# A position-dependent 3x3 filter layer issued in another order, with two of its sums done by accumulating DMAs

### What is the reference?

```python
def _ddf_mul(x, cf, sf):
    B, C, H, W = x.shape
    xp = jnp.pad(x, ((0, 0), (0, 0), (PAD, PAD), (PAD, PAD)))
    out = jnp.zeros_like(x)
    for t in range(K * K):
        u, v = (t // K, t % K)
        patch = xp[:, :, u:u + H, v:v + W]
        out = out + patch * cf[:, :, t, None, None] * sf[:, t:t + 1, :, :]
    return out
...
out = _ddfpack(x, Ws, bs, W1, b1, W2, b2, std_ch)
out = jnp.where(out >= 0, out, NEG_SLOPE * out)
out = jax.lax.conv_general_dilated(out, Wc, window_strides=(1, 1), padding='SAME', dimension_numbers=('NCHW', 'OIHW', 'NCHW'))
out = out + bc[None, :, None, None]
return x + out * RES_SCALE
```

### What was edited?

Of the eight sums of a step, two become DMAs that GpSimd issues and that add one tile of products onto another in SBUF (`DMA_PAIRS`: tap 1 onto tap 0, tap 3 onto tap 2). VectorE makes one sum (tap 5 onto tap 4) instead of two, GpSimd five instead of six. GpSimd finishes the sums of a step within the next one. TensorE issues the spreads and convolution taps of the first six taps in pairs, and turns the next step's weights ahead of the last convolution tap instead of behind it. The small filter operations of VectorE and one of ScalarE stand elsewhere in the step. There are still four residual slots. The buffers in `work` are laid out anew for this, and it grows from 15840 to 16000 columns.

```diff
@@ -67,10 +67,11 @@
 SF_HI, SF_MID, SF_LO = slice(0, 3), slice(3, 5), slice(5, 6)
 CF_HI, CF_MID, CF_LO = slice(1, 6, 2), slice(2, 5, 2), slice(0, 1)
-CHAIN = (6, 7, 8)
-NPOOL = 6
-POOL_STEPS = 6
-FREED_AT = {1: 1, 2: 5, 3: 2, 4: 3, 5: 4}
+DMA_PAIRS = ((0, 1), (2, 3))
+CHAIN = (4, 5)
+POOL_TAPS = (6, 8, 7)
+POOL_STEPS = 5
+FREED_AT = {0: 1, 2: 2, 6: 3, 8: 4, 7: 5}
 RSLOTS = 4
@@ -175,18 +176,17 @@
 
         at = 0
-        cc_parts = carve(TAPS * MID).rearrange("p (t m) -> p t m", t=TAPS)
         resid = carve(RSLOTS * 1024).rearrange("p (n s f) -> p n s f", n=RSLOTS, s=2)
-        prod0 = carve(2 * 1024).rearrange("p (n f) -> p n f", n=2)
-        prod = carve((NPOOL - 1) * 1024).rearrange("p (n f) -> p n f", n=NPOOL - 1)
-        sumb = carve(1024)
+        total = carve(2 * 1024).rearrange("p (n f) -> p n f", n=2)
+        prod = {t: carve(1024) for t in (0, 1, 2, 3) + POOL_TAPS}
         sf_st = carve(2 * 512)[0:FROWS, :].bitcast(BF16).rearrange("p (n f) -> p n f", n=2)
         f4 = carve(512)
         fq = carve(16 * FR)
-        fsum, fsd, frec = carve(32), carve(32), carve(32)
+        fsum, fsd, frec = (l0c[:, 32 * j:32 * j + 32] for j in range(3))
         f_parts = carve(16 * FROWS // 2).bitcast(BF16).rearrange("p (j g v) -> p j g v", j=16, g=PRODS)
-        cf_parts = carve(FROWS // 2).bitcast(BF16).rearrange("p (g s t) -> p g s t", g=PRODS, s=2)
-        cf_res = carve(TAPS)
+        cc_parts = prod[8][:, 0:TAPS * MID].rearrange("p (t m) -> p t m", t=TAPS)
+        cf_parts = prod[8][:, 128:128 + FROWS // 2].bitcast(BF16).rearrange("p (g s t) -> p g s t", g=PRODS, s=2)
+        cf_res = prod[8][:, 256:256 + TAPS]
 
@@ -238,6 +238,7 @@
             sem(n) for n in ("spread_ready", "prod_done", "chain_done", "pool_done", "y_done", "y_edge"))
         conv_ready, out_done = sem("conv_ready"), sem("out_done")
+        added = [sem(f"added{k}") for k in range(len(DMA_PAIRS))]
         resid_in = [sem(f"resid_in{j}") for j in range(RSLOTS)]
@@ -507,8 +508,8 @@
                 if u >= 2:
                     before, tap = divmod(u - 2, TAPS)
-                    if tap in CHAIN[1:]:
-                        pe.wait_ge(chain_done, 2 * before + tap - CHAIN[0])
+                    if tap == CHAIN[1]:
+                        pe.wait_ge(chain_done, before + 1)
                     else:
@@ -534,6 +535,12 @@
                     mm.then_inc(conv_ready, 1)
 
+            def conv_taps(b, *taps):
+
+                if b >= 0:
+                    for t in taps:
+                        conv_tap(b, t)
+
             pe.wait_ge(mlp_in, 16)
@@ -570,17 +577,29 @@
             pe.wait_ge(sel_cf_done, 1)
             for i in range(NS):
-                for t in range(TAPS):
-                    spread_filter(i, t)
-                    if i >= LAG:
-                        conv_tap(i - LAG, t)
-                    if i % 2 == 0 and i // 2 + 1 < NF:
-                        if t == 0:
-                            filters(i // 2 + 1)
-                        if t == 2:
-                            turn_filters(i // 2 + 1)
-                    if t == TAPS - 1 and i + 1 < NS:
-                        turn_split(i + 1)
+                b, f = i - LAG, i // 2 + 1
+                opens = i % 2 == 0 and f < NF
+                if opens:
+                    filters(f)
+                spread_filter(i, 0)
+                spread_filter(i, 1)
+                conv_taps(b, 0, 1)
+                spread_filter(i, 2)
+                spread_filter(i, 3)
+                conv_taps(b, 2, 3)
+                spread_filter(i, 4)
+                spread_filter(i, 5)
+                conv_taps(b, 4, 5)
+                if opens:
+                    turn_filters(f)
+                spread_filter(i, 6)
+                conv_taps(b, 6)
+                spread_filter(i, 7)
+                conv_taps(b, 7)
+                spread_filter(i, 8)
+                if i + 1 < NS:
+                    turn_split(i + 1)
+                conv_taps(b, 8)
             for b in range(NS - LAG, NB):
@@ -699,7 +718,7 @@
                     act.wait_ge(resid_in[i % RSLOTS], 64 * (i // RSLOTS + 1))
                 n = rows_of(i)
-                summed = prod0[:, i % 2, 0:256 * n].rearrange("p (r w) -> p r w", w=W)
+                summed = total[:, i % 2, 0:256 * n].rearrange("p (r w) -> p r w", w=W)
                 for s in range(2):
@@ -761,12 +780,11 @@
                 if more and not even:
                     filt_split(f)
+                    filt_split_mid(f)
                 if i:
...
                 if more and even:
                     filt_square(f)
-                if more and not even:
-                    filt_split_mid(f)
                 if i < len(NORM["act"]):
@@ -997,15 +1015,15 @@
                 u, n = TAPS * i + t, 256 * rows_of(i)
                 dve.wait_ge(spread_ready, u + 1)
-                if t == 0 and i >= 2:
+                if t == CHAIN[0] and i >= 2:
                     dve.wait_ge(y_done, i - 1)
                 if t in FREED_AT and i:
                     dve.wait_ge(pool_done, POOL_STEPS * (i - 1) + FREED_AT[t])
-                if t == CHAIN[0] and i:
-                    dve.wait_ge(pool_done, POOL_STEPS * i)
+                for k, (_, addend) in enumerate(DMA_PAIRS):
+                    if t == addend and i:
+                        dve.wait_ge(added[k], 16 * i)
                 spread = spread_ps[u % 2][:, 0:n]
-                dst = prod0[:, i % 2, 0:n] if t == 0 else prod[:, t - 1, 0:n] if t < NPOOL \
-                    else sumb[:, 0:n] if t == CHAIN[0] else spread
+                dst = total[:, i % 2, 0:n] if t == CHAIN[0] else spread if t in CHAIN else prod[t][:, 0:n]
                 dy, dx = t // 3, t % 3
@@ -1015,10 +1033,8 @@
                 u, n = TAPS * i + t, 256 * rows_of(i)
                 dve.wait_ge(prod_done, u + 1)
-                if t == CHAIN[2]:
-                    dve.wait_ge(chain_done, 2 * i + 1)
-                dve.tensor_tensor(sumb[:, 0:n], spread_ps[u % 2][:, 0:n], sumb[:, 0:n], ALU.add)\
-                   .then_inc(chain_done, 1)
+                a = total[:, i % 2, 0:n]
+                dve.tensor_tensor(a, spread_ps[u % 2][:, 0:n], a, ALU.add).then_inc(chain_done, 1)
 
@@ -1161,24 +1177,28 @@
                 for row in step_rows(i):
                     wait_normalised(dve, row)
-                for t in range(TAPS):
-                    tap(i, t)
-                    if more and even:
-                        if t == 4:
-                            square_sum(f)
-                        if t == 6:
-                            filter_reciprocal(f)
-                        if t == 7:
-                            filter_normalise(f)
-                    if more and not even:
-                        if t == 2:
-                            split_residue(f)
-                        if t == 4:
-                            split_last(f)
-                add(i, CHAIN[1])
+                tap(i, 0)
+                tap(i, 1)
+                tap(i, 2)
+                if more and not even:
+                    split_residue(f)
+                tap(i, 3)
+                if more and not even:
+                    split_last(f)
+                tap(i, 4)
+                tap(i, 5)
+                add(i, 5)
+                tap(i, 6)
+                tap(i, 7)
+                if more and even:
+                    square_sum(f)
+                tap(i, 8)
+                if more and even:
+                    filter_reciprocal(f)
                 if i >= LAG:
                     final(i - LAG)
-                add(i, CHAIN[2])
+                if more and even:
+                    filter_normalise(f)
             for b in range(NS - LAG, NB):
@@ -1237,31 +1257,29 @@
                             tap_argument(n + 1, k)
 
-            def sum_step(i, o):
-
-                n, done = 256 * rows_of(i), POOL_STEPS * i
-                a, p = prod0[:, i % 2, 0:n], [None] + [prod[:, t, 0:n] for t in range(NPOOL - 1)]
-                if o == 0:
-                    pool.wait_ge(prod_done, TAPS * i + 2)
-                    pool.tensor_tensor(a, a, p[1], ALU.add).then_inc(pool_done, 1)
-                if o == 1:
-                    pool.wait_ge(prod_done, TAPS * i + 4)
-                    pool.tensor_tensor(p[2], p[2], p[3], ALU.add).then_inc(pool_done, 1)
-                if o == 2:
-                    pool.wait_ge(prod_done, TAPS * i + 5)
-                    pool.wait_ge(pool_done, done + 1)
-                    pool.tensor_tensor(a, a, p[4], ALU.add).then_inc(pool_done, 1)
-                if o == 3:
-                    pool.wait_ge(prod_done, TAPS * i + 6)
-                    pool.wait_ge(pool_done, done + 2)
-                    pool.tensor_tensor(p[2], p[2], p[5], ALU.add).then_inc(pool_done, 1)
-                if o == 4:
-                    pool.wait_ge(pool_done, done + 4)
-                    pool.tensor_tensor(a, a, p[2], ALU.add).then_inc(pool_done, 1)
```

(46 more changed lines are left out.)

### What did one profiled run look like?

One profiled execution on the slowest core, in us unless ns is written; L12 is line 12 of the kernel. 1 busy time (PEld: TensorE's weight loads), 2 busy tenths in 40 slices (PEclk: granted clock), 3 DMA queues, 4 the chain that ended last, 5 costly groups with the idle time before them and its releaser, 6 DMA issues.

```text
span 995.7 us, 18474 instructions; the slowest of 8 cores (989.1 to 995.7 us)
## 1 busy us (share of the span) xinstructions
PE 828.8 (83%) x7234; PEld 397.6 (40%) x7234; DVE 836.6 (84%) x1115; ACT 433.1 (43%) x873; POOL 744.7 (75%) x416
## 2 busy tenths in 40 slices
PE   4787888888778876467989898989898989989896
PEld 4676777777667765121222222222222222222222
DVE  3699888988988887598889989888988898889971
ACT  0667777877777786233232222323232223121210
POOL 2357877877877786298888788878888797888770
PEclk9788888988988899557999999999999999999999
DMA  8423333333331120400122222223231313222212
GB/s 202 154 87 88 96 89 88 97 91 107 118 98 45 45 56 24 95 0 1 43 70 59 64 64 64 65 50 78 46 82 43 83 45 75 53 69 59 64 43 64
DMA packets 36896, 71.31 MB, mean 72 GB/s; under 512 B 4701, under 2 KB 21598, under 8 KB 34890
## 3 DMA queue, kind: packets, MB, share of 16 engines
q1 hardware_dynamic: 36522, 69.87, 26.9%
q10 hardware_dynamic: 288, 0.27, 0.1%
HBM read 36.31 MB, written 16.78 MB: 53 GB/s over the span
## 4 chain that ended last, share of the span: by engine, by line
PE 53%; DVE 34%; issue 8%; ACT 2%; DMA 1%; POOL 1%; SPq 0%; DVEq 0%; POOLq 0%; ACTq 0%
PE bank L531 25%; PE bank L515 13%; DVE bank L1011 6%; PE bank L448 5%; PE bank L392 4%; DVE work L1027 4%; DVE work L1020 4%; DVE work L859 3%; DVE work L837 2%; PE bank L479 2%; DVE work L822 2%; DVE work L868 2%; DMA image<-in_x 1%; DVE work L796 1%; DVE work L1011 1%
## 5 line engine op out<-in xcount | busy, mean ns | idle before, releaser
L1011 DVE TENSOR_TENSOR work<-bank,image 128x1024 f32<-128x1024 f32 (+1 forms) x231 | 276.4, 1205 | 56.0 <-PE bank L515 55.9
L531 PE MATMUL bank<-image,l1c 64*64 64x512 f32 x2304 | 313.0, 618 | 12.5 <-DVE work L1027 12.5
L515 PE MATMUL bank<-work,sel_sf 108*128 108x512 bf16 x585 | 186.4, 401 | 47.4 <-ACT work L694 32.5
L448 PE MATMUL bank<-work 128*64 128x128 f32 (+1 forms) x2304 | 163.5, 295 | 24.5 <-ACT work L629 23.5
L629 ACT ACTIVATE work<-work 128x1024 f32<-128x1024 f32 x128 | 134.5, 1051 | 70.4 <-DVE work L859 68.7
L448 PEld LDWEIGHTS bank<-work 128*64 128x64 f32 x2304 | 136.9, 155 | 39.0 <-ACT work L629 28.9
L515 PEld LDWEIGHTS bank<-work,sel_sf 108*128 108x128 bf16 x585 | 35.5, 98 | 257.3 <-issue 165.1
L694 ACT ACTIVATE work<-bank 108x1024 bf16<-108x1024 bf16 (+1 forms) x33 | 33.4, 1012 | 208.9 <-PE bank L498 208.9
L1264 POOL TENSOR_TENSOR work<-work 128x1024 f32<-128x1024 f32 (+1 forms) x33 | 77.0, 2332 | 56.6 <-DVE work L1020 56.1
L859 DVE TENSOR_TENSOR work<-l0c,bank 128x1024 f32<-128x1024 f32 x83 | 99.3, 1201 | 22.4 <-PE bank L448 21.7
L531 PEld LDWEIGHTS bank<-image,l1c 64*64 64x64 f32 x2304 | 61.8, 132 | 139.2 <-issue 110.8
(11 more groups left out here) (121 smaller groups left out, 1071.0 us busy)
## 6 DMA issues: line engine op xcount, KB each, us to landing
work<-image SPq DMA_DIRECT2D x128, 128.0 KB, 2.4
out<-work SPq DMA_DIRECT2D x64, 256.0 KB, 3.3
image<-in_x SPq DMA_DIRECT2D x14, 1024.0 KB, 5.8
work<-in_xt SPq DMA_DIRECT2D x51, 256.0 KB, 3.5
work<-in_xt SPq DMA_DIRECT2D x17, 288.0 KB, 3.8
image<-in_x SPq DMA_DIRECT2D x4, 256.0 KB, 6.7
work<-in_x SPq DMA_DIRECT2D x1, 1024.0 KB, 7.4
l1c<-in_l_const SPq DMA_DIRECT2D x1, 571.5 KB
```

Of the source, the lines that this page charges most:

```text
L448: mm = pe.matmul(low_ps[m % 2][C * s:C * s + C, out_lo:out_hi], xt_sb[:, NG * q + j, s, :], moving[s][:, lo:hi], start=(j == 0), stop=(j = ...
L515: mm = pe.matmul(spread_ps[u % 2][:, 512 * k:512 * k + 512], sel_sf_sb[:, t, :], sf_st[:, i % 2, 512 * k:512 * k + 512], start=True, stop= ...
L531: mm = pe.matmul(conv_ps[C * h:C * h + C, s, :], wconv_sb[C * s:C * s + C, t, :], E[C * s:C * s + C, r0:r0 + 2, dx:dx + W], start=(t == 0) ...
L1011: dve.tensor_tensor(dst.rearrange("p (r w) -> p r w", w=W), spread.rearrange("p (r w) -> p r w", w=W), E[:, r0:r0 + rows_of(i), dx:dx + W] ...
```

### How fast was the old version?

| | before |
|---|---|
| time, median of 3 runs | 998.27 us (997.21 to 998.66) |
| profiled execution, its time / its span on the slowest core | 997.56 us / 995.7 us |
| busy: PE / DVE / POOL / ACT | 828.8 / 836.6 / 744.7 / 433.1 us |
| chain that ended last | PE 53%, DVE 34%, issue 8%, ACT 2% |
| DMA moved | 71.31 MB, mean 72 GB/s |

### What was expected?

TensorE was taken to pace layer 1's step: 0.7 us from pairs and 1.12 us from the earlier turn, less 0.4 us of returning waits, give 1.4 us in 30 steps, 43 us; forecast 955 us, range 940 to 985.

### Did it help?

Run time went down by 5.8%.

The changed kernel takes 940.75 us (median), against 998.46 us for the kernel before on the same chip: a ratio of 0.9421, 95% interval 0.9402 to 0.9439. That is 57.7 us faster. One of its four runs took 1012.27 us, with four cores at a lower granted clock, and the ratio leaves it out. The profiled execution has a span of 939.4 us on its slowest core.

The account below looks back on a forecast made before the run.

Parts of the forecast that it names:

- TensorE paces the step, VectorE follows: Layer 1: TensorE sets the 16.28 us step; VectorE's products idle 56.0 us behind the spreads, 1.7 us in each of 33 steps.
- The order brings 1.4 us a step, and the removed sum buys little by itself: Layer 1: TensorE's new order saves 1.4 us in each of 30 steps; VectorE's dropped sum, about 1.2 us, gains little alone.
- Three pairs save 0.7 us a step: TensorE, first six taps: pairing spreads and convolution taps avoids changes of kind, estimated 0.24 us each, 0.7 us for three pairs.
- The turn ahead of the last tap hides 1.12 us a step: TensorE, step end: turning weights before the last convolution tap hides its 1.12 us wait for ScalarE's copy.
- 0.4 us a step come back as waits on the residual sum: Layer 1 step: some 0.4 us of the saving is lost again to waits on VectorE's residual sum.
- The length of a step: Layer 1: a step takes 16.28 us, one L1264 to the next, and 14.9 us after the change.
- GpSimd and the DMAs: GpSimd: five sums, 11.8 us, leave 3.1 us for two issues, each under 1.5 us; accumulating DMAs land in 5 us.

### Why was the prediction right, and where its sum was not?

The prediction was 955 us, range 940 to 985; the measured 940.75 us lies 0.75 us inside its lower bound, and the kernel is faster, as forecast. The gain was put at 43 us and was 57.7 us. That the time fell inside the range owes something to luck, as the condition that decides the outcome (below) was not in the sum.

**The main cause.** The gain is TensorE's: its order now leaves it almost no idle time, 97% busy instead of 91% in the middle of layer 1, with fewer changes between spreads and convolution taps. An undisturbed step went from 16.96 to 14.82 us. That order only pays because VectorE's one remaining sum stands in the middle of the step and frees both pairs of PSUM banks before the next step starts. With the new order and the old sums (VectorE's two at the end of the step) the kernel took 1010.9 us, slower than before (996.6 us on that chip): the first two spreads of a step waited 1.07 and 1.81 us for those sums. With the new sums and the old order it took 986.2 us. With the new order, the DMAs and two VectorE sums in mid-step it took 957.7 us. So the place of the sums is worth about 53 us under the new order, 12 us of it through the clock, and their number 17 us. The 53 us are the place by argument: that kernel also had the DMAs and fewer GpSimd sums, though GpSimd paced neither.

**"TensorE paces the step, VectorE follows": right.** Taking away VectorE's sum and giving two to DMAs saved only 10.4 us under the old order. A load of 1.2 us removed in 33 steps would have been 40 us if VectorE had paced it.

**"The order brings 1.4 us a step, and the removed sum buys little by itself": the step that failed.** Each clause was near the truth under one condition, and the condition was missing. The order alone brought nothing (17.00 us a step instead of 16.96) and then lost 12 us more in steps at a lower clock. The kernel before held a sign: the second VectorE sum stood behind the residual sum, so the second pair of banks came free last of all, and a paired order asks for it a whole convolution tap earlier. The prediction counted the removed sum as 1.2 us of VectorE's time and gave no price to the banks that it held.

**"Three pairs save 0.7 us a step": about right.** The prediction took 0.24 us for the changes of kind and called it a third of 0.67 us, which is 0.22. A pair takes 2.85 us instead of 3.11, three make 0.78 us. With the pairs undone an undisturbed step was 0.89 us longer, and the kernel took 958.6 us, 17.8 us over the changed one. Part of it is no change of kind: without pairs the first convolution tap also waits 0.62 us for the residual sum in every second step.

**"The turn ahead of the last tap hides 1.12 us a step": too large.** With the turn put back alone, an undisturbed step was 0.47 us longer, and the kernel took 947.3 us, 6.5 us over the changed one. Where filter matmuls follow the turn they cover the copy anyway. In the other steps the changed kernel still waits for it: between 500 and 900 us TensorE waited 26.8 us for ScalarE's copy of the turned weights before, 11.4 us now, and 14.8 us with the turn put back. An earlier turn does not bring the copy forward as far, as ScalarE can still stand in the leaky ReLU, which waits for GpSimd's last sum (rows below).

**"0.4 us a step come back as waits on the residual sum": they did not.** TensorE waited 7.6 us for it between 500 and 900 us before, in 24 waits, and 0.4 us in the changed kernel, as a second spread now stands ahead of the first convolution tap. The term had the wrong sign and made the forecast gain too small.

**How the terms add up.** With pairs, turn and filter matmuls all as before the change (and the new sums) the kernel took 986.2 us, 45.4 us over the changed one, while undoing the pairs, the turn and the place of the filter matmuls singly costs 17.8 + 6.5 + 3.3 = 27.6 us. In undisturbed steps they nearly add: 0.89 + 0.47 + 0.25 = 1.61 us singly, against 16.60 - 14.82 = 1.78 us with all three undone. Most of the gap is the changed kernel's longer steps, which lose 7.0 us in 28 steps; with one of the three undone the loss was 0, 0.5 and 2.3 us, so each single comparison leaves part of it out.

**The length of a step: mis-sized.** 16.28 us was read off one step; every second one takes 17.64 us, as the filters come in it. The mean gain was 489.8 - 435.9 = 53.9 us in 29 steps, 1.86 us in each instead of 1.4. The forecast step of 14.9 us is close to the measured 14.82 by luck: it starts from the shorter of two steps and takes off too little.

**GpSimd and the DMAs: the bounds held, the landing was put too low.** The prediction allowed an issue 1.5 us and took 5 us to landing, 8 us being the danger. These rows of the changed kernel's timeline show the issues:

```profile
693.74 2.36 POOL L1282 TENSOR_TENSOR work<-work 128x1024 f32<-128x1024 f32 x1
696.04 0.86 POOL L1265 DMA_DIRECT2D work<-work  x1
696.65 2.65 POOL L1282 TENSOR_TENSOR work<-work 128x1024 f32<-128x1024 f32 x1
698.96 1.18 POOL L1265 DMA_DIRECT2D work<-work  x1
699.56 2.97 POOL L1282 TENSOR_TENSOR work<-work 128x1024 f32<-128x1024 f32 x1
```

The issues overlap the sums on both sides. From the first row to the end of the last it is 702.53 - 693.74 = 8.79 us, and three undisturbed sums last 3 x 2.36 = 7.08 us, so the two issues cost GpSimd 1.7 us, 0.9 us each. Five sums and two issues make 13.5 us of a step of 14.8 us. The landing took 6.4 us, and GpSimd spent the rest waiting for it, 30 times and 35.3 us in all between 500 and 900 us.

Most of the 7.0 us in longer steps begins with GpSimd being late. Between 500 and 900 us VectorE waited 5.6 us for it on that core, against no such wait before, and ScalarE's leaky ReLU 208.8 us instead of 53.5 us. In five steps VectorE waited 0.49 to 1.58 us for GpSimd's last sum, and these steps were 0.4 to 1.6 us too long, 4.0 us together. The longest of them:

```profile
551.83 1.06 ACT L726 ACTIVATE image<-work 128x1024 f32<-128x1024 f32 x1 [11.78 <-POOL work L1282]
...
551.90 1.23 DVE L1029 TENSOR_TENSOR work<-bank,image 128x1024 f32<-128x1024 f32 x1 [1.58 <-POOL work L1282]
...
555.75 1.48 PE L516 MATMUL bank<-work,sel_sf 108*128 108x512 bf16 x4 [2.29 <-ACT work L713]
```

GpSimd's last sum holds up the product and the leaky ReLU, the copy stands behind the leaky ReLU, and TensorE waits 2.29 us for the copy; the step is 1.6 us too long. Behind that wait the granted clock was 0.72 between 555 and 561 us, an estimated 6 x 0.28 = 1.7 us, and the next step was 1.75 us too long. What makes GpSimd late in some steps and not in others, the landing of the DMAs or something else, no run separates.

### What carries over to other kernels?

When an order of issue asks for buffers earlier, look at who frees them last; an order and the placement of the consumer's last operations are one change, and either alone can be worth nothing or less. Price terms one by one by the length of an undisturbed step, and not only by the time: a second limit that only the fastest kernel meets hides part of each. Read the length of a repeated step over a whole period of the pattern (here two steps), not from one.

### What did the runs show of the hardware?

- An accumulating DMA within SBUF of 512 KB, issued by GpSimd, landed in 6.4 us (median of 64), in 5.4 us with the pairs undone, and one of 256 KB in 3.5 us. Two issues cost GpSimd 1.7 us of its time. The page "DMA: Bandwidth & Descriptors" of the Trainium skill, section "Anatomy of one DMA — SWDGE (gpsimd) path", fits a DMA issued from GpSimd as 2.0 us plus its bytes over 436 GB/s; for 512 KB that is an estimate of 3.2 us. The traces here show twice that for DMAs that add, beside residual DMAs and stores, and the measurement decides.
- The residual DMAs of 128 KB rose from 2.4 to 5.5 us with these beside them, at a DMA share of 0.68 instead of 0.26, and no engine waited for them between 500 and 900 us.
- Changing between the bf16 spreads and the f32 convolution taps has a price on TensorE: two of each took 2.85 us in pairs and 3.11 us singly, 0.26 us for one more change there and back. They differ in type and in the shape of their weights (108x128 and 64x64); which of the two costs it, no run separates.
- The granted clock can fall behind waits of 1 to 2 us inside an otherwise busy loop. In the new order with the old sums it fell towards its lower level (1.2 of 2.4 GHz; 0.57 of full speed on average between 566 and 574 us) at waits of 1.07 and 1.81 us, and the step took 2.6 us longer than its like. In the changed kernel it fell behind a wait of 2.29 us. The same 1.07 and 1.81 us in the steps around it had no such effect, and the kernel before waited 1.12 us in every step at a clock of 1.00, so what decides it stays open.
